# Transposing tiles 10 to 15 by DMA instead of by TensorE in an attention and tree-FFN layer

## The diff under test

`TD = 10` replaces `TPB = 16` wherever the code chooses the way of the transpose: tiles 10 to 15 are transposed by the SyncE queue's DMA, with semaphores `d_xt` by parity, and TensorE's transposes, ScalarE's copies and their waits end at tile 9. The counts of the two waits for all transposes grow with it.

```diff
+TD = 10
     def xt_ready(eng, t):
-        if t < TPB:
+        if t < TD:
             eng.wait_ge(a_xt, t + 1)
         else:
-            eng.wait_ge(d_xt[t % 2], 16 * ((t - TPB) // 2 + 1))
+            eng.wait_ge(d_xt[t % 2], 16 * ((t - TD) // 2 + 1))
...
         for t in range(NF, NT):            # SyncE
             Y.wait_ge(v_xn, t + 1)
-            if t >= TPB:
+            if t >= TD:
                 Y.dma_start_transpose(out=xnt3(t), in_=s_xn[t % 2]).then_inc(d_xt[t % 2], 16)
             load_x(t + 3)
...
-        G.wait_ge(d_xt[0], 16 * TPB // 2)
+        G.wait_ge(d_xt[0], 16 * (NT - TD) // 2)
...
-            if t + 1 < TPB:
+            if t + 1 < TD:
                 copy_xt(t + 1, 4)          # ScalarE
...
-                    S.wait_ge(d_xt[1], 16 * TPB // 2)
+                    S.wait_ge(d_xt[1], 16 * (NT - TD) // 2)
...
-            if NF + 2 <= t < TPB + 2:      # VectorE, ln_apply
+            if NF + 2 <= t < TD + 2:
                 V.wait_ge(t_xt, t - 1)
-            elif t >= TPB + 2:
-                V.wait_ge(d_xt[k], 16 * ((t - TPB) // 2))
+            elif t >= TD + 2:
+                V.wait_ge(d_xt[k], 16 * ((t - TD) // 2))
...
-            if t + 1 < TPB:                # TensorE, step t
+            if t + 1 < TD:
 
                 T.wait_ge(a_v, NF)
                 if t > NF:
                     T.wait_ge(a_xt, t + 1)
                 transpose_xn(t + 1, 4)
```

## What the kernel has to compute

```python
xn = _layernorm(x)                       # x: 16 x 2048 x 1024, float32
# linear attention, 16 heads of 64
q, k, v = heads(xn @ Wq.T + bq), heads(xn @ Wk.T + bk), heads(xn @ Wv.T + bv)
q, k = feature_map(q), feature_map(k)    # where(x > 0, x + 1, exp(x))
kv = einsum('bhnd,bhnm->bhdm', k, v)
norm = maximum(einsum('bhnd,bhd->bhn', q, k.sum(axis=2)), 1e-6)
attn = merge(einsum('bhnd,bhdm->bhnm', q, kv) / norm[..., None]) @ Wo.T + bo
# 8 trees of 255 nodes: silu of the nodes on the path that the signs choose
logits = xn @ W_in.T + b_in
ffn = (silu(logits) * path_map(logits > 0)) @ W_out.T
x = x + attn + ffn
```

## Baseline

| what | value |
| --- | --- |
| time of the profiled execution | 963.63 us |
| span of its slowest core | 962.6 us (cores 960.2 to 962.6) |
| TensorE matmuls busy | 935.5 us, 97% of the span |
| VectorE, ScalarE busy | 43%, 34% |
| granted clock, every core | 1.0 |
| load of `s_win`: issue at 61.81 us, to landing | 65.3 us |
| transposing DMAs: count, first issue, median to landing | 16, 142.93 us, 3.0 us |
| x loads, all of the kernel: median to landing | 3.7 us |

### One profiled run, no edit

How to read it: one execution, slowest core, us unless ns; L and a number is a source line. 1 busy time by engine, 2 the same in 40 slices (tenths; PEclk the granted TensorE clock), 3 DMA queues, 4 the chain that set the end, 5 groups by cost and what they waited for, 6 DMA issues and landing times.

```text
span 962.6 us, 13089 instructions; the slowest of 8 cores (960.2 to 962.6 us)
## 1 busy us (share of the span) xinstructions
PE 935.5 (97%) x4864; PEld 428.7 (45%) x4864; DVE 415.9 (43%) x617; ACT 327.7 (34%) x450; POOL 17.2 (2%) x29
## 2 busy tenths in 40 slices
PE   2999999999999999999999999999999999999998
PEld 1444444444444444444444444444444444444443
DVE  4545556755557116414711651371146117314711
ACT  2254443344355107303610640274045107304500
POOL 3010000000010000000000000000000000000000
DMA  9859934444355121022012102710220130022011
GB/s 192 173 109 203 203 102 111 118 97 103 99 85 92 44 89 42 1 88 88 1 44 88 44 1 88 147 28 1 110 66 1 44 110 22 1 88 88 1 45 65
DMA packets 40333, 75.14 MB, mean 78 GB/s; under 512 B 19280, under 2 KB 19408, under 8 KB 40272
## 3 DMA queue, kind: packets, MB, share of 16 engines
q1 hardware_dynamic: 31312, 54.35, 18.4%
q0 software_dynamic: 8528, 18.88, 12.3%
q10 hardware_dynamic: 432, 1.08, 0.4%
HBM read 72.20 MB, written 16.78 MB: 92 GB/s over the span
## 4 chain that ended last, share of the span: by engine, by line
PE 95%; DMA 2%; DVE 1%; ACT 1%; issue 1%; ACTq 0%; DVEq 0%
PE p L880 23%; PE p L705 22%; PE p L848 22%; PE p L820 11%; PE p L869 11%; DMA s_wq<-x 2%; PE p L839 1%; PE p L723 1%; PE p L737 1%; PE p L695 1%; PE p L858 0%; DVE s_st L486 0%; ACT s_xnt L348 0%; DVE s_st L487 0%; DVE s_msk L609 0%
## 5 line engine op out<-in xcount | busy, mean ns | idle before, releaser
L705 PE MATMUL p<-s_kvw,s_xnt 128*128 128x512 bf16 x1024 | 230.1, 382 | 4.4 <-ACT s_xnt L348 4.4
L848 PE MATMUL p<-s_xnt,s_win 128*128 128x512 bf16 x1024 | 225.9, 379 | 1.4 <-DVE s_msk L609 1.4
L880 PE MATMUL p<-s_kvw,s_msk 128*128 128x512 bf16 x1024 | 226.4, 379 | 0.0
L638 DVE TENSOR_TENSOR s_x<-p,s_x 128x1024 f32<-128x1024 f32 x31 | 38.0, 1224 | 281.7 <-PE p L880 281.7
L848 PEld LDWEIGHTS p<-s_xnt,s_win 128*128 128x128 bf16 x1024 | 100.1, 98 | 122.5 <-issue 2.2
L880 PEld LDWEIGHTS p<-s_kvw,s_msk 128*128 128x128 bf16 x1024 | 100.2, 98 | 120.8
L705 PEld LDWEIGHTS p<-s_kvw,s_xnt 128*128 128x128 bf16 x1024 | 99.2, 98 | 121.4 <-issue 8.2
L413 ACT ACTIVATE s_phi<-p,s_bcol 128x512 bf16<-128x512 f32 x64 | 43.7, 683 | 320.9 <-PE p L820 320.9
L869 PE MATMUL p<-s_wo,s_phi 128*128 128x512 bf16 x512 | 115.9, 379 | 0.0
L820 PE MATMUL p<-s_xnt,s_wq 128*128 128x512 bf16 x512 | 114.6, 379 | 0.0
L869 PEld LDWEIGHTS p<-s_wo,s_phi 128*128 128x128 bf16 x512 | 50.1, 98 | 60.4
(11 more groups left out here) (83 smaller groups left out, 428.9 us busy)
## 6 DMA issues: line engine op xcount, KB each, us to landing
s_x<-x SPq DMA_DIRECT2D x60, 512.0 KB, 3.7
y<-s_x SPq DMA_DIRECT2D x31, 512.0 KB, 2.6
s_wo<-wot POOLq DMA_DIRECT2D x2, 2048.0 KB, 21.1
s_win<-wint POOLq DMA_DIRECT2D x1, 4096.0 KB, 65.3
s_kvw<-woutt POOLq DMA_DIRECT2D x1, 4096.0 KB, 29.6
s_kvw<-wkt POOLq DMA_DIRECT2D x8, 256.0 KB, 19.1
s_kvw<-wvt POOLq DMA_DIRECT2D x8, 256.0 KB, 28.6
s_wq<-wqt POOLq DMA_DIRECT2D x1, 2048.0 KB, 36.7
```

The costliest lines, as they stand in the source:

```text
L638: V.tensor_tensor(s_x[buf_x(s)], pp[slot], s_x[buf_x(s)], ALU.add).then_inc(v_y, 1)
L705: i = T.matmul(pp[slot][:, 512 * half:512 * (half + 1)], s_xnt[g][:, 512 * c + 128 * q:512 * c + 128 * (q + 1)], s_w[:, 1024 * c + 512 * h ...
L848: i = T.matmul(pp[slot][:, 512 * ab:512 * (ab + 1)], s_win[:, 2048 * c + c0:2048 * c + c0 + 128], s_xnt[g][:, 512 * c:512 * (c + 1)], star ...
L880: i = T.matmul(pp[slot][:, 512 * half:512 * (half + 1)], s_msk[:, 512 * n + 128 * i_:512 * n + 128 * (i_ + 1)], s_wout[:, 1024 * n + 512 * ...
```

## Measured

Change in run time: +2.1%.

The kernel after takes 984.48 us (984.01 to 984.88) against 963.85 us before: ratio 1.0212, 95% interval [1.0195, 1.0228], so 20.6 us slower.

The account below looks back on a forecast made before the run. TensorE was taken to bound the stage, its matmuls back to back. 963.9 us before, less 2.7 saved, plus a 19 us wait for tile 10's transpose, gave about 980; predicted 979 us, range 962.5 to 984 us.

Parts of the forecast that it names:

- What the change saves: Steps between two kv groups: 0.44 us off each of six steps without TensorE's transposes, 2.7 us in all.
- That the small packets would meet W_in's big ones one by one: DMA queues, 95 to 127 us: if turns go by packets, a transpose's 67 small packets an engine meet 67 big ones.
- The less costly case: Transpose delayed as a whole like an x load (6 us): tiles 10 and 12 wait 3 us or so each, about 967 us.
- the small packets pass between the big ones and keep the saving: Strongest other side: every transpose lands within its 6.9 us, giving 961.2 us; chance of faster 0.17.
- Where the transpose would land: Tile 10's transpose lands when the load of W_in is nearly done, 122 us; its K projection could start at 102.8 us.
- the size of the stall: TensorE at tile 10's K projection: a wait of about 19 us, once; later tiles find the queue free.
- the prediction's own sum of 980: Whole kernel: 963.9 - 2.7 + 19, about 980 us; the time stated was 979 us.

## Afterwards

### Why the prediction was right in its cause and short in its sum

**The main cause.** The change put the transposes of tiles 10 and 11 beside the load of W_in. On the DMA engines its queue and W_in's went packet for packet (400 and 400 in 10 us), so that tile 10's transpose, over 1000 small packets, landed 27.0 us after its issue instead of 3.0, and TensorE stood 20.71 us at that tile's K projection. With W_in's load moved behind the last transpose and the six transposes left as DMAs, no transpose took over 4.5 us and the kernel took 960.96 us, 0.34% less than before. The Trainium skill ("DMA: Bandwidth & Descriptors", Queues, rings and completion order) says that each DMA engine goes round its queues a packet at a time; the trace agrees, with 400 packets to 400. The counts are of all 16 engines together; the order on one engine is not shown.

**What the change saves: right.** The prediction took 0.44 us from each of six steps by TensorE's transposes, 2.7 us. The steps became 7.39 us, and without the collision the kernel gained 3.1 us (interval 2.0 to 4.5).

**That the small packets would meet W_in's big ones one by one: right.** The prediction had this as a condition and built its sum on it. In plain copies of 256 KB beside W_in, 1024 pieces landed after 26.1 us and 128 rows after 11.3 us; W_in in packets a quarter as big cut the wait to 6.90 us. The less costly case that it gave beside this, a delay as a whole like that of an x load (6 us) and about 967 us, did not occur, nor did the small packets pass between the big ones and keep the saving. (By the prediction's own figures the 967 us was a little high: 3.0 + 6 - 6.9 is a wait of 2.1 us, not 3, for each of two tiles, and about 965 us.)

**Where the transpose would land: nearly right.** The prediction let it land when W_in's load ends, estimated at 122 us, and put TensorE's arrival at 102.8 us, 19 us of waiting. W_in's load landed at 61.7 + 60.9 = 122.6 us and the transpose at 95.86 + 26.95 = 122.81 us; the first matmul started at 123.05 us. TensorE came at 102.35 us, since the 0.44 us of TensorE's own transposes of this tile had already gone: 20.71 us, 1.7 us more. The transpose also moved its first packets only after 100 us, some 4 us after its issue, which the prediction did not have; that it landed only 0.8 us later than forecast all the same fits the counts: W_in's queue moved 872 packets from 100 us on, fewer than the transpose had, so that W_in's end decided.

**The term that was missing: TensorE's clock.** The prediction charged the wait alone and put nothing for the matmuls behind it. TensorE finished tile 9 at 102.35 us. From 108 us its granted clock was 0.50, the 1.2 GHz level, and it stayed there into tile 10's K projection, which took 5.89 us instead of 3.63: 2.3 us more. By stretches of 2 and 1 us in the kernel after (busy times of the engines, then the granted clock, DMA share, GB/s):

```profile
104.00:106.00 2.00, 0.00 (x0) 0.00 (x0) 0.00 (x0) 0.00 (x0) 0.00 (x0) 1.00 1.03 185
106.00:108.00 2.00, 0.00 (x0) 0.00 (x0) 0.00 (x0) 0.00 (x0) 0.00 (x0) 0.80 1.05 183
108.00:110.00 2.00, 0.00 (x0) 0.00 (x0) 0.00 (x0) 0.00 (x0) 0.00 (x0) 0.50 1.06 185
...
124.00:126.00 2.00, 2.00 (x7) 0.63 (x6) 0.00 (x0) 0.00 (x0) 0.00 (x0) 0.50 0.96 333
126.00:127.00 1.00, 1.00 (x4) 0.45 (x3) 0.00 (x0) 0.00 (x0) 0.00 (x0) 0.50 0.00 0
127.00:128.00 1.00, 1.00 (x5) 0.33 (x3) 0.00 (x0) 0.00 (x0) 0.00 (x0) 0.66 0.00 0
128.00:130.00 2.00, 2.00 (x25) 0.94 (x24) 0.88 (x1) 0.00 (x0) 0.00 (x0) 1.00 0.00 0
```

**The sum and the range.** 963.85 - 2.7 + 20.7 + 2.3 = 984.2 us, measured 984.48. The prediction said 979 us and ended its range at 984.0. The step that failed is the size of the stall: 19 us of waiting, and nothing for the slower clock after it, where the kernel after shows 20.7 + 2.3 = 23.0 us. The stated time also lay a little under the prediction's own sum of 980.

### What to carry to other kernels

Before a transfer of many small packets is put on the path, look in the DMA view at what else is in flight: beside W_in's load it needed about one big packet's time for each of its own, so count packets per engine, not bytes, and set that against the slack (102.35 - 95.86 = 6.5 us in the kernel after). A latency read in a quiet stretch (3.0 us) says nothing of a busy one (27.0 us). Where the transfer must stay, move the bulk load to a stretch without such transfers (960.96 us here); packets of a quarter of the size took back only part of the loss (973.2 us, still above the 964.1 of before). And add to a long stall of TensorE the slower clock of the matmuls that follow.

### What the runs showed of the hardware

- A new transfer's first packet came late beside W_in: tile 10's transpose was issued at 95.86 us, and the SyncE queue moved no packet from 98 to 100 us and 59 from 100 to 102 us; from 102 us on the queues went one for one (84 to 83). The same gap, none from 98 to 100 us, stood with W_in's packets a quarter as big, and goes with the landing at 13.1 us where 10 were expected. A plain copy from ScalarE's queue, issued at 95.5 us in another run, had moved only 4 packets by 100 us, so the gap is neither the transposing kind's nor SyncE's alone. What the transfer waits for in that gap was not tried.
- The issue of tile 11's transpose held the SyncE queue for 16.80 us instead of 1.23, while tile 10's was still in flight, and the x load of tile 14 came out only behind it, at 120.23 us. It cost nothing here: tile 11's transpose landed at 103.38 + 21.6 = 125.0 us, before its K projection, and TensorE waited for no other DMA there.
- TensorE's granted clock was still 1.00 from 104 to 106 us, though its last matmul had ended at 102.35 us, and 0.50 from 108 us. With W_in in quarters it was 0.50 from 109 us, at the end of a wait of 6.90 us, and the K projection there took 5.96 us instead of 3.63; behind the waits of 0.50 and 1.78 us it was 1.00.
